# A convolution and a Haar mixing layer with the residual kept in memory, and the inverse transform's steps rearranged

## The edit

The convolution result is now also written to a tensor in memory, and four steps ahead of its inverse unit it is read back into the result buffer, where VectorE adds the inverse transform to it; the four transposes and the addition among the coefficients are gone, and GpSimd writes the branch sum straight into `coef`. The row matmuls of the inverse and the last addition come one step later. In a step TensorE mixes first, and the column transform of an item is done a step earlier. `cols` has two buffers, the results a ring of seven, and the result has a PSUM bank of its own; for the last image the spectrum, the columns and the result alternate between two banks each. An image takes 69 steps of the schedule instead of 71. The order of operations within a step changes on ScalarE, VectorE and GpSimd, as do the table layouts that go with it.

```diff
-STEPS = 64 + 71 * BATCH + 8
+STEPS = 64 + 69 * BATCH + 8
...
+RING = 7
+B_SPEC, B_ROWS, B_CONV, B_COEF, B_MIX, B_COLS, B_DONE = 0, 1, 2, 3, 4, 6, 7
...
+def spec_bank(k):
+
+    return B_COEF if k >= N_ITEMS - ITEMS - 1 and k % 2 else B_SPEC
+def cols_bank(v):
+    return B_ROWS if v >= N_UNITS - 2 * UNITS and v % 2 else B_COLS
+def done_bank(v):
+    return B_CONV if v >= N_UNITS - 2 * UNITS and v % 2 else B_DONE
+def users(bank, n):
+
+    return n if n and bank(n - 1) == bank(n) else n - 1
...
 def schedule():
...
-            inv_at[end + 10 + j] = b * 2 * UNITS + j
+            inv_at[end + 8 + j] = b * 2 * UNITS + j
         for j in range(ITEMS - 1):
-            item_at[end - 28 + j] = b * 2 * ITEMS + j
+            item_at[end - 27 + j] = b * 2 * ITEMS + j
...
-        spec = sb("spec", [P, 4, 2, SIDE])
+        spec = sb("spec", [P, 2, 2, SIDE])
...
-        both = sb("both", [P, 512])
...
-        cols = sb("cols", [P, 2, 2, SIDE], f32r)
-        done = sb("done", [P, 2, 2, SIDE])
+        cols = sb("cols", [P, 2, 2, 2, SIDE], f32r)
+        done = sb("done", [P, RING, 2, SIDE])
...
+        conv_dram = nc.dram_tensor("conv_dram", [N_UNITS, P, 2, SIDE], f32, kind="Internal")
...
         def _(sp):
...
+            def keep_conv(u):
+                sp.wait_ge(conv_ready, u + 1)
+                sp.dma_start(conv_dram[u], conv[:, u % 2, :, :]).then_inc(kept[u % 2], 16)
+
+            def load_resid(v):
+                sp.wait_ge(kept[v % 2], 16 * (v // 2 + 1))
+                after(sp, stored[v % RING], 16 * (v // RING))
+                sp.dma_start(done[:, v % RING, :, :], conv_dram[v]).then_inc(resid_loaded[v % RING], 16)
+
             def store(v):
                 after(sp, done_ready, v + 1)
-                sp.dma_start(out[v], done[:, v % 2, :, :]).then_inc(stored[v % 2], 16)
+                sp.dma_start(out[v], done[:, v % RING, :, :]).then_inc(stored[v % RING], 16)
...
+                    keep_conv(fwd_at[step])
-                if step - 1 in inv_at:
-                    store(inv_at[step - 1])
+                if step - 2 in inv_at:
+                    store(inv_at[step - 2])
+                if step + 4 in inv_at:
+                    load_resid(inv_at[step + 4])
...
         def _(pe):
...
-            def turn_spec(k):
-                after(pe, thresholded, k)
-                v = ps[:, B_TURN, :].rearrange("p (r b m) -> p r b m", r=2, b=NBLK)
-                for g in range(2):
-                    for qb in range(NBLK):
-                        last = nc.tensor.transpose(v[:, g, qb, :], spec[:, k % 4, g, qb * P:(qb + 1) * P], eye[:, :])
-                last.then_inc(turn_psum, 1)
...
             for step in range(STEPS):
                 if step + 1 in item_at:
-                    haar_cols(item_at[step + 1], upto(inv_at, step - 2))
+                    mix_channels(item_at[step + 1])
+                if step + 2 in item_at:
+                    haar_cols(item_at[step + 2])
                 if step + 1 in fwd_at:
                     conv_rows(fwd_at[step + 1])
-                if step - 1 in inv_at:
-                    inv_rows(inv_at[step - 1], upto(item_at, step + 1))
-                if step + 1 in item_at:
-                    mix_channels(item_at[step + 1])
+                if step - 2 in inv_at:
+                    inv_rows(inv_at[step - 2])
                 if step in fwd_at:
                     conv_cols(fwd_at[step])
                 if step in inv_at:
                     inv_cols(inv_at[step])
                 if step - 1 in fwd_at:
                     haar_rows(fwd_at[step - 1])
-                if step - 2 in item_at:
-                    turn_spec(item_at[step - 2])
...
         def _(act):
             for step in range(STEPS):
+                if step - 1 in inv_at:
+                    cols_to_high(inv_at[step - 1])
                 if step - 2 in fwd_at:
                     take_coef(fwd_at[step - 2])
-                if step - 1 in inv_at:
-                    cols_to_high(inv_at[step - 1])
-                if step + 1 in item_at:
-                    take_spec(item_at[step + 1])
                 if step + 1 in inv_at:
                     turn_high(inv_at[step + 1])
+                if step in item_at:
+                    sign_and_size(item_at[step])
+                if step + 2 in item_at:
+                    take_spec(item_at[step + 2])
                 if step + 1 in fwd_at:
                     take_rows(fwd_at[step + 1])
-                if step in item_at:
-                    sign_and_size(item_at[step])
...
         def _(dve):
...
+                if u >= 2:
+                    dve.wait_ge(kept[u % 2], 16 * (u // 2))
...
-            def gather(k):
-                _, h, q = item_place(k)
-                dve.wait_ge(both_ready, k + 1)
-                dve.wait_ge(turn_psum, k + 1)
-                view = "p (r b m) -> p r b m"
-                V.tensor_tensor(coef[:, h, :, 2 * q:2 * q + 2, :, :].rearrange("p b g c r -> p r b (g c)"),
-                                ps[:, B_TURN, :].rearrange(view, r=2, b=NBLK), both[:, :].rearrange(view, r=2, b=NBLK),
-                                ALU.add).then_inc(thresholded, 1)
...
             def take_done(v):
                 dve.wait_ge(done_psum, v + 1)
-                if v >= 2:
-                    dve.wait_ge(stored[v % 2], 16 * (v // 2))
-                V.tensor_copy(done[:, v % 2, :, :].rearrange("p c w -> p (c w)"), ps[:, B_SPEC, :]).then_inc(done_ready, 1)
+                dve.wait_ge(resid_loaded[v % RING], 16 * (v // RING + 1))
+                result = done[:, v % RING, :, :].rearrange("p c w -> p (c w)")
+                V.tensor_tensor(result, ps[:, done_bank(v), :], result, ALU.add).then_inc(done_ready, 1)
...
             for step in range(STEPS):
-                if step in item_at:
-                    scale(item_at[step])
-                if step - 3 in item_at:
-                    gather(item_at[step - 3])
+                for b in range(BATCH):
+                    if step == last_forward_step(b) + 7:
...
                 if step - 1 in inv_at:
                     cols_to_low(inv_at[step - 1])
...
-                if step - 2 in item_at:
-                    soft(item_at[step - 2])
-                if step - 1 in inv_at:
-                    take_done(inv_at[step - 1])
+                if step - 1 in item_at:
+                    soft(item_at[step - 1])
+                if step + 1 in item_at:
+                    scale(item_at[step + 1])
+                if step - 2 in inv_at:
+                    take_done(inv_at[step - 2])
                 if step in fwd_at:
                     take_conv(fwd_at[step])
...
         def _(pool):
...
             def add_branches(k):
                 pool.wait_ge(soft_ready, k + 1)
-                after(pool, thresholded, k)
...
+                G.tensor_tensor(coef[:, h, :, 2 * q:2 * q + 2, :, :].rearrange("p b g c r -> p r b (g c)"), v[:, 0], v[:, 1],
+                                ALU.add).then_inc(thresholded, 1)
...
             for step in range(STEPS):
-                if step - 1 in item_at:
-                    diff(item_at[step - 1])
                 if step + 1 in inv_at:
                     turn_low(inv_at[step + 1])
-                if step - 2 in item_at:
-                    add_branches(item_at[step - 2])
+                if step in item_at:
+                    diff(item_at[step])
+                if step - 1 in item_at:
+                    add_branches(item_at[step - 1])
```

More of the change, by code:

```diff
@@ L37, in last_forward_step @@
 def last_forward_step(b):
-    return 64 + 71 * b
+    return 64 + 69 * b
+def spec_bank(k):
[6 more added lines that the diff above has]
+    return n if n and bank(n - 1) == bank(n) else n - 1
 def schedule():
@@ L57, in conv_wavelet_kernel @@
 def conv_wavelet_kernel(nc, x, net_tab, bias,
-                        mix_t, v_tab, tau_tab, norm_tab, rows_tab, fwd_tab, inv_tab, blk_tab, eye_tab, out):
+                        mix_t, v_tab, tau_tab, norm_tab, rows_tab, fwd_tab, inv_tab, blk_tab, out):
     f32 = mybir.dt.float32
@@ L78, in conv_wavelet_kernel @@
         inv_blk = sb("inv_blk", [P, P], f32r)
-        eye = sb("eye", [P, P])
         mix = sb("mix", [P, PAR * CH])
@@ L107, in conv_wavelet_kernel @@
         taps = spec[:, 0, :, :].rearrange("p a b -> p (a b)")
-        inv_in = both[:, :].rearrange("p (b w) -> p b w", b=NBLK)
+        inv_in = done[:, 1, :, :]
         blk_in = done[:, 0, 0, 0:P]
@@ L128, in conv_wavelet_kernel @@
         y_loaded = [sem(f"y_loaded{s}") for s in range(2)]
-        stored = [sem(f"stored{s}") for s in range(2)]
+        kept = [sem(f"kept{s}") for s in range(2)]
+        resid_loaded = [sem(f"resid_loaded{s}") for s in range(RING)]
+        stored = [sem(f"stored{s}") for s in range(RING)]
         rows_psum = sem("rows_psum")
@@ L140, in conv_wavelet_kernel @@
         mix_psum = sem("mix_psum")
-        turn_psum = sem("turn_psum")
         scaled = sem("scaled")
```

(106 more changed lines are left out.)

12 lines of the change are left out of this document (4 added, 8 removed).

## The computation

```python
# layer 0, _L0_conv_ref (kernel k: outer products of two small filter networks, per channel)
y = jnp.fft.irfft2(u_f * k_f, s=(fft_size, fft_size))[..., :L, :L]
out = y + x * bias[:, None, None]
...
# layer 1, _L1_conv_ref
f1 = haar2d(x)
acc = jnp.zeros_like(f1[:, :conv_w.shape[1]])
for i in range(v.shape[0]):                       # two branches
    f3 = f1 * v[i]
    f4 = jnp.einsum('bchw,oc->bohw', f3, conv_w[i])
    f5 = jnp.sign(f4) * jax.nn.relu(jnp.abs(f4) - tau[i])
    acc = acc + f5
y = haar2d(acc, inverse=True)
return y + x
```

## Where the time went without the edit

| quantity | before |
| --- | --- |
| median of 3 runs (lowest to highest) | 2212.51 us (2210.28 to 2214.13) |
| the profiled execution: time, span | 2210.48 us, 2208.7 us |
| granted TensorE clock, mean of the span | 0.985 |
| busy share of the span: PE, DVE, ACT, POOL | 91%, 62%, 55%, 53% |
| share of the chain that ended last: PE, DVE, POOL | 77%, 9%, 5% |
| DMA: bytes moved, mean rate, share of the 16 engines (main queue) | 291.12 MB, 132 GB/s, 45.8% |
| Toeplitz loads per forward unit | `toep_y` 256 KB, `toep_x` 128 or 256 KB |
| image load per forward unit, store per inverse unit | `img` 256 or 512 KB, `out` 256 KB |
| POOL, mean of one: threshold subtraction L528, branch sum L535, low part L541 | 1906, 1275, 1430 ns |
| DVE, mean of one: scaling L462, soft threshold L468, residual sum L476, result copy L489 | 1220, 1356, about 690, 688 ns |

### Profiler output for the unedited kernel

The page is one execution under the profiler, slowest core; times in us unless marked ns, Lnnn a source line. Parts: engine busy times, 40 slices in busy tenths (PEclk is TensorE's granted clock), DMA queues, the critical chain, the costliest instruction groups (busy, mean ns, idle before and its releaser), DMA issues.

```text
span 2208.7 us, 43821 instructions
## 1 busy us (share of the span) xinstructions
PE 2020.5 (91%) x16912; PEld 1847.9 (84%) x16912; DVE 1370.6 (62%) x1842; ACT 1207.9 (55%) x1796; POOL 1167.3 (53%) x772
## 2 busy tenths in 40 slices
PE   5999997999999998999999998899999999677655
PEld 4889997899899997899899998899999998566544
DVE  2225556766746666776756667766656666788744
ACT  1335555666555555666645555666645555556433
POOL 0004445666545555666635555666635555677633
PEclk9999999999999999999999999999999999999889
DMA  5775552444565553344475554244465554011122
GB/s 162 189 201 166 157 156 53 119 126 127 157 185 167 164 164 91 92 133 125 137 200 160 164 164 125 75 125 131 128 194 167 165 164 116 20 44 44 52 77 86
DMA packets 214939, 291.12 MB, mean 132 GB/s; under 512 B 16721, under 2 KB 148305, under 8 KB 214737
## 3 DMA queue, kind: packets, MB, share of 16 engines
q1 hardware_dynamic: 214736, 288.33, 45.8%
HBM read 220.89 MB, written 67.37 MB: 131 GB/s over the span
## 4 chain that ended last, share of the span: by engine, by line
PE 77%; DVE 9%; POOL 5%; issue 4%; DMA 3%; ACT 2%; DVEq 0%; SPq 0%; POOLq 0%; ACTq 0%
PE ps L268 11%; PE ps L307 11%; PE ps L325 10%; PE ps L259 9%; PE ps L279 9%; PE ps L334 6%; PE ps L258 5%; PE ps L270 5%; PE ps L294 5%; PE ps L295 4%; PE ps L316 4%; DVE mixed L468 3%; POOL both L535 3%; DMA img<-in_x 3%; DVE cols L482 2%
## 5 line engine op out<-in xcount | busy, mean ns | idle before, releaser
L541 POOL TENSOR_TENSOR turned<-coef,turned 128x512 fp32r<-128x512 f32 x256 | 366.2, 1430 | 630.4 <-ACT turned L392 630.4
L528 POOL TENSOR_TENSOR mixed<-mixed,t_sb 128x1024 f32<-128x1024 f32 x256 | 487.8, 1906 | 256.5 <-ACT mixed L383 256.5
L451 DVE SCALAR_TENSOR_TENSOR conv<-img,bias_sb,ps 128x256 f32<-128x256 f32 x512 | 223.2, 478 | 522.1 <-PE ps L270 522.1
L371 ACT COPY coef<-ps 128x512 f32<-128x512 f32 x256 | 155.6, 608 | 558.1 <-PE ps L279 558.1
L535 POOL TENSOR_TENSOR both<-mixed 128x512 f32<-128x512 f32 x256 | 326.3, 1275 | 145.1 <-DVE mixed L468 145.1
L462 DVE TENSOR_TENSOR mixed<-ps,v_sb 128x1024 f32<-128x1024 f32 x256 | 312.2, 1220 | 64.8 <-POOL both L535 49.4
L259 PE MATMUL ps<-toep_x,img 128*128 128x128 f32 x2048 | 337.1, 277 | 16.2 <-DMA img<-in_x 8.4
L468 DVE SCALAR_TENSOR_TENSOR mixed<-mixed,signs 128x1024 f32<-128x1024 f32 x256 | 347.2, 1356 | 0.0
L307 PEld LDWEIGHTS ps<-mix,spec 64*128 64x128 f32 x4096 | 253.6, 190 | 109.6 <-issue 91.7
L307 PE MATMUL ps<-mix,spec 64*128 64x128 f32 x4096 | 303.0, 288 | 29.3 <-DVE mixed L462 18.5
L268 PE MATMUL ps<-toep_y,rows 128*128 128x256 f32 x1024 | 327.5, 402 | 0.2 <-DVE conv L451 0.2
(11 more groups left out here) (37 smaller groups left out, 2711.4 us busy)
## 6 DMA issues: line engine op xcount, KB each, us to landing
toep_y<-taps_dram SPq DMA_DIRECT2D x256, 256.0 KB, 4.1
img<-in_x SPq DMA_DIRECT2D x128, 512.0 KB, 4.9
out<-done SPq DMA_DIRECT2D x256, 256.0 KB, 4.2
img<-in_x SPq DMA_DIRECT2D x128, 256.0 KB, 3.8
toep_x<-taps_dram SPq DMA_DIRECT2D x128, 256.0 KB, 3.5
toep_x<-taps_dram SPq DMA_DIRECT2D x128, 128.0 KB, 3.1
v_sb<-in_v_tab SPq DMA_DIRECT2D x1, 512.0 KB, 5.3
t_sb<-in_tau_tab SPq DMA_DIRECT2D x1, 512.0 KB, 6.1
```

Of the source, the lines that this page charges most:

```text
L528: G.tensor_tensor(v, v, t_sb[:, h * ITEMS + q, :].unsqueeze(2).to_broadcast([P, 16, CH]), ALU.subtract).then_inc(diff_ready, 1)
L541: G.tensor_tensor(turned[:, v % 2, 1, :, :, :].rearrange("p c b (g r) -> p c (b g) r", r=2), coef[:, h, :, :, 2 * cp:2 * cp + 2, :].rearra ...
```

## A guess before measuring

TensorE was taken to bound the middle of the span and a chain across engines the last image. Savings of 97 + 31 + 26 + 12 - 12 = 154 us gave about 2058 us, range 2015 to 2110.

## Measured

The edit saved 8.8% of the run time.

The changed kernel takes 2016.74 us (median of 4 runs, 2014.57 to 2017.82) against 2211.4 us for the kernel before in the same runs: 194.7 us less, a ratio of 0.9117, 95% interval 0.9101 to 0.9133. The forecast was 2058 us, 2015 to 2110.

What follows compares the result with a forecast made beforehand.

Steps and rivals of the forecast that it cites:

- The middle of the span is bound by TensorE: Middle of the span: removing transposes, 0.43 us an item, some 225 of 256 items beside forward work, gives about 97 us.
- Only TensorE's work counts there: Middle of the span: VectorE's residual sum and the new waits cost nothing, as long as loads are on time.
- Items beside inverse units in the last image: Last image: column buffers and later row matmuls cut steps from 6.03 to 5.0 us; 31 steps save about 31 us.
- Inverse units alone: End of the last image: 3.09 us a unit becomes 2.3 us; 33 steps save about 26 us.
- Two steps fewer: Schedule of each image: two steps fewer give perhaps 3 us an image, 12 us in all.
- The first image loses 12 us to the added traffic: First image: 256 KB on top of 640 bring DMA from 0.71 near 1.0 by bytes, priced at 12 us.
- The other way that it allowed for: Throughout: added traffic delays loads, each of 256 forward steps waits 0.7 us, about 2237 us; chance of slower 0.06.

## Looking back

### Why the prediction was right, and which terms of its sum were mis-sized

A forward unit is the convolution and row transform of two channels of half an image, an item the column transform, mixing and threshold of four coefficient rows, an inverse unit the transform back of two channels of half an image. Forward units of one image run beside inverse units of the image before; items run beside both. At a change of images and at the end of the last image no forward unit runs.

The time fell by 194.7 us (2211.4 to 2016.74), and the main cause, though less than half of it, is TensorE's time: with the four transposes of each item issued again in the changed kernel, read by nothing, it took 2102.57 us, 85.8 us more, and a step beside forward work went from 7.64 back to 8.07 us. Next come the later row matmuls of the inverse (37.0 us lost when only they and the last addition are moved back) and the two fewer steps an image (29.6 us lost when only the schedule of 71 steps is put back). These three make 152.4 us, if they add. Each may be a few us larger, as the kernel before took 2208.86 us in the runs beside them, 2.5 us less than beside the changed kernel. The first half of the first image, where the added memory traffic makes loads late, takes about 12 us back.

- **The middle of the span is bound by TensorE, so the transposes' 0.43 us an item come back there.** Right: steps in the second half of an image went from 8.08 to 7.64 us. The count was off: the forecast put 225 items beside forward work, 97 us. By the schedule of the kernel before, the transposes of 31 items fall beside the first half of each of images 2 to 4, and of 28 beside each second half: 205 x 0.43 is 88 us, against the 85.8 us lost when they were put back into the changed kernel.
- **Only TensorE's work counts there, and VectorE's sum of the residual costs nothing.** Right in the second half of an image: with the transposes put back, a step of the changed kernel took 8.07 us, against 8.08 before. Not quite in the first: there it took 7.17 us against 7.24, and the three first halves of images 2 to 4 took 650.4 us against 669.4 (both kernels with transposes): something besides TensorE's work counted there. Nor does taking out the transposes alone give their time. With the kernel before stripped of all but the first item's and nothing rearranged, the time fell by only 56.2 us, to 2152.59 us (from 2208.75 in the same runs): in the first half of an image, where TensorE has less to do, the step went from 7.24 to 7.09 us and then hung on ScalarE, which copied the coefficients before the column result that the row matmuls need. With those two copies exchanged as well, the step was 6.82 us and the time 2123.71 us, 85.0 us below before. In the changed kernel the column result is copied first too, and with its row matmuls moved back its steps there stayed at 6.74 us; whether the later row matmuls alone would hide that chain is not shown.
- **Items beside inverse units in the last image, 6.03 to 5.0 us, through the later row matmuls and two column buffers, with GpSimd as the next limit.** The limit was named rightly: GpSimd was busy 100.00 of 100 us there. The size wasn't, and the cause only in part. The step came out at 5.32 us, as GpSimd's low half of `turned`, an operand of the inverse, took 2.25 us and not 1.4. And 6.03 us was above the mean: 32 units took 182.5 us before (5.70 each) and 161.8 after, 20.7 us less and not 31. With the row matmuls moved back, these steps stayed at 5.31 us, so it isn't they that shortened them. What did is among the rest: VectorE's sum among the coefficients is gone, the order of operations is new, the columns have two buffers and the banks alternate; no run separated these.
- **Inverse units alone, 3.09 to 2.3 us.** Right in mechanism, too small: 1.90 us, 37.5 us for the stretch and not 26. Without the later row matmuls there is nothing of it: with them moved back, 3.09 us and a wait of 1.40 us for the split of the column result into a high and a low part returned, though the two column buffers stayed. Whether the later row matmuls would do it with one buffer is not shown. The chain that was expected to remain is what remains: TensorE waits 0.47 us for GpSimd's half of `turned` in every second unit.
- **Two steps fewer, 3 us an image, 12 us in all.** This was the worst-sized term. No row stood behind it. A step at the change of images holds an item and no forward unit; with 71 steps put back the two more cost 4.08 us each, as TensorE then waits 1.8 us for VectorE's scaling, and the kernel took 29.6 us longer. The changes of image gained 32.8 us and the start of the last image's inverse 17.8 us, of which 26.7 and 8.4 us went again with the 71 steps.
- **The first image loses 12 us to the added traffic.** Right in size: its first half went from 113.7 to 125.5 us, and TensorE's waits for an image load there from 8.4 to 16.4 us (lines below, kernel before and changed kernel). Between 30 and 170 us the DMA share rose from 0.71 to 0.82, not to 1.0: loads came late before it was full. Three variants of the kernel before, without the residual's traffic, took 115.2 to 116.6 us for this stretch, three of the changed kernel, with it, 125.0 to 128.9 us. No run took that traffic alone out of the changed kernel, so that the 12 us are its doing is not shown by itself.
- **The other way that it allowed for: the traffic delays the forward steps throughout, and the time is 2237 us.** It didn't: in the middle, from 700 to 800 us, the DMA share is 0.82, and TensorE is busy 100.00 of 100 us.

The waits of TensorE in the first half of the first image (us in total, times, longest us), before and after:

```profile
PE ps L259 <- DMA img<-in_x: 8.4, 14, 2.1
```

```profile
PE ps L284 <- DMA img<-in_x: 16.4, 23, 2.7
```

The forecast of 2058 us was 41 us too high, and the measured time lies 2 us inside the lower end of its range. Two terms were too large by 11 us (transposes) and 10 us (items beside inverse units), two too small by 12 us (inverse units alone) and 18 us (steps); that these nearly cancel is luck. Most of what is missing lies where the sum had no term: 19 us in the first halves of images 2 to 4 (56.7 gained, 37.7 of it lost again with the transposes put back), 9 us ahead of the last image's first column copy and 6 us at the changes of image (what the 71 steps left of 17.8 and 32.8). With the 21 us at the items beside inverse units these make up the 54 us of the gain (194.7 and 12 lost, less 152.4) that the three runs don't account for. The new order, the lighter VectorE, the second column buffer and, in the last image, the alternating banks may all have a part; no run splits it, and its cause stays open.

### What to carry to other kernels

Where one engine is full, the time of an instruction there times the number of steps in which it is full is what removing it can give, and the count deserves as much care as the duration. Then look for the chain that comes next under the freed engine: in the kernel before, moving one copy ahead of another on ScalarE was worth 28.9 us of the transposes' 85. In a pipelined schedule, price a step fewer by the steps at the change of images, where they are bound by another engine, and not by guess: 4.08 us each here. Where TensorE waits for a result to be split by two other engines before the next matmul (1.40 us of a 3.09 us step), running that matmul a step later hides the wait; a second buffer alone didn't.

### What the runs showed of the hardware

Where VectorE's soft threshold and an instruction of GpSimd overlap, the one that starts second takes longer. The soft threshold, with two operands in SBUF, takes 1.22 us in the forward stretch, and 2.30 us where it starts 0.06 us behind GpSimd's branch sum of 1.28 us; GpSimd's low part of `turned` takes 1.30 us beside inverse work alone and 2.25 us where it starts inside that soft threshold. The sums are as if each waited for the end of the other: the threshold ends 1.08 us after the branch sum, the low part (from 1842.55 to 1844.80) 1.13 us after the threshold (1843.67), each not far from its own length.

The Trainium skill, "SBUF — State Buffer", section "Who interferes with whom", says that a VectorE instruction with two SBUF inputs contends with a GpSimd instruction that reads SBUF, and names it an exclusive lock. The 2.30 against 1.22 us and the 2.25 against 1.30 us agree with it. By that rule GpSimd's step would be 1.30 + 1.89 + 1.28 = 4.47 us (an estimate from the rows) if the threshold had one operand elsewhere; no run tried that.
